# A graph-transformer layer: key comparisons written into the attention, projection by channels into its final tile, residual and self loops added by POOL

### What does this kernel compute?

```python
edge_index = jnp.stack([src, dst])
xn = _layernorm(x, axis=-1)
x = x + gnn(xn, edge_index) + mix(xn)      # mix: attention with 8 heads, then @ Wo.T + bo
x = x + ffn(_layernorm(x))
# gnn: agg(h) = segment_sum(w[:, None] * h[dst], src), w = dinv[src] * dinv[dst], self loops included
h = agg(xn @ W1 + b1)
h = relu(batch_norm(h))
h = agg(h @ W2 + b2)
```

### What does the change do?

Of the key chunks, 13 are compared before the attention and 7 (56 columns) in it, one column to a step in steps 4 to 19 of each head pair, in half chunks of four with loads of their own. All four head pairs are written out in place of the loop. The zero fill is interleaved with the first scatter, and the first four scatters use copies 0 and 1 alone. The inverse of the softmax sums, the split of Wo into a high and a low part, and the last pair's sum are cut into pieces and partly put into the last pair. The projection runs channel by channel over four blocks of nodes, ACT moves it straight into `ACC`, and all tiles but the last are normalised ahead of the counts. POOL adds the identity to each finished block of counts, and later x and bo to `ACC`. `rsqrt` has one operation less, and its last link is left to the caller.

```diff
-        KEY_QK = [0, 2, 3, 5, 6, 8, 9, 10, 11]
+        KEY_QK = [0, 1, 2, 2, 3, 4, 4, 5, 5]
+        KEY_FULL = KEY_V + KEY_QK[-1]
+        COPY_OF = [0, 1, 0, 1] + [(2, 0, 1)[c % 3] for c in range(EC - 4)]
...
-            sp.wait_ge(o_sum, NPAIR)
+            sp.wait_ge(o_sum, NPAIR - 1)
...
-            for c in range(0, 64):
+            for m in range(5):
+                fill(m)
+            scatter(0)
+            fill(5)
+            for c in range(1, 64):
                 scatter(c)
...
-            gp.wait_ge(xr_b, NB)
+            gp.wait_ge(const_done, 1)
             for b in range(NB):
+                gp.wait_ge(ct_ready, b + 1)
+                nc.gpsimd.tensor_tensor(CTR[b][:, blk(b)], CTR[b][:, blk(b)].bitcast(F32), ident[:, :],
+                                        ALU.add).then_inc(ct_self, 1)
+            gp.wait_ge(xr_in, 16 * (NB + 1))
+            for b in range(NB):
+                n = P if b < NB - 1 else LAST
                 gp.wait_ge(wo_out, b + 1)
-                nc.gpsimd.tensor_tensor(ACC[:, b, :], ACC[:, b, :], WT[:, b % 2, :], ALU.add).then_inc(acc_done, 1)
+                nc.gpsimd.tensor_tensor(ACC[0:n, b, :], ACC[0:n, b, :], XR[0:n, b, :], ALU.add).then_inc(xr_add, 1)
+            for b in range(NB):
+                gp.wait_ge(xr_add, b + 1)
+                nc.gpsimd.tensor_tensor(ACC[:, b, :], ACC[:, b, :], bo_all[:, :], ALU.add).then_inc(acc_done, 1)
...
-                if b >= 2:
-                    act.wait_ge(acc_done, b - 1)
-                nc.scalar.activation(WT[:, b % 2, :], PS[:, b % 4 + 4, :], ACT.Copy).then_inc(wo_out, 1)
+                nc.scalar.activation(ACC[:, b, :], PS[:, b % 4 + 4, :], ACT.Copy).then_inc(wo_out, 1)
...
             def att_steps(p):
                 for i in range(2 * NB):
                     neg_step(p, i)
-                    if first(p) and i == 1:
-                        V.memset(ACC[:, NB - 1, :], 0.0).then_inc(x_pad, 1)
-                    if first(p) and 3 <= i < 3 + KCOLS:
-                        compare_last(i - 3)
-                    if first(p) and i == 3 + KCOLS:
-                        ve.wait_ge(key_cmp, NKC)
-                        index_keys(NKC - 1)
+                    k = 4 * HALF * p + i - 4
+                    if 4 <= i and k < EC - KEY_FULL * KCOLS:
+                        compare_late(k)
+                        if k % KCOLS == KCOLS - 1:
+                            ve.wait_ge(key_part, 2 * (k // KCOLS + 1))
+                            index_keys(KEY_FULL + k // KCOLS)
...
-                    if first(p) and i >= NB:
-                        if i == NB:
-                            ve.wait_ge(xr_in, 16 * (NB + 1))
-                        V.tensor_tensor(ACC[:, i - NB, :], ACC[:, i - NB, :], bo_all[:, :], ALU.add).then_inc(xr_b, 1)
...
-            att_steps(0)
-            with ve.Fori(1, NPAIR) as p:
+            for p in range(NPAIR):
                 att_steps(p)
...
-                V.tensor_tensor(c[2][:, blk(b)], c[2][:, blk(b)], ident[:, :], ALU.add)
                 V.tensor_tensor(c[0][:, :], c[0][:, :], c[1][:, :], ALU.add).then_inc(ct_sum, 1)
...
                 if b == 7:
-                    ve.wait_ge(acc_done, NB)
                     ve.wait_ge(r_ps, NPAIR * NT)
...
             counts(*C_PARTS[0])
-            for p in range(NPAIR):
-                normalise(2, p)
-                if p > 0:
-                    normal_low(2, p - 1)
-            normal_low(2, NPAIR - 1)
+            normalised(2)
             roots(0)
...
-            project(0, 6)
-            spread_sums(2)
-            project(6, NB)
-
+            for c in range(KC):
+                pe.wait_ge(on_lo, c + 1)
+                for b in range(4):
+                    project_part(b, c)
+                if c == 1:
+                    spread_sums(1)
+            for b in range(4, 8):
+                pe.wait_ge(on_lo, 2 * NPAIR)
+                pe.wait_ge(wo_out, b - 3)
+                for c in range(KC):
+                    project_part(b, c)
+                if b == 4:
+                    spread_sums(2)
...
-                pe.wait_ge(ct_ready, b + 1)
+                pe.wait_ge(ct_self, b + 1)
```

More of the change, by code:

```diff
@@ L51, in gps_layer @@
     KCOLS = 8
+    HALF = KCOLS // 2
     ZW = 1280
@@ L129, in gps_layer @@
         key_eq = at("key_eq", 166, [P, KCOLS, EP], BF16)
-        key_late = at("key_late", 110, [P, KCOLS, EP], BF16)
-        krow_late = at("krow_late", 116, [P, KCOLS * EP], F32)
+        key_half = at("key_half", 154, [P, HALF, EP], BF16)
+        krow_half = [at(f"krow_half{r}", 150 + 2 * r, [P, HALF * EP], F32) for r in range(2)]
         krow = [at(f"krow{r}", 168 + 4 * r, [P, KCOLS * EP], F32) for r in range(2)]
@@ L218, in gps_layer @@
         krow_in = [sem(f"krow_in{r}") for r in range(2)]
-        krow_last = sem("krow_last")
+        krow_half_in = [sem(f"krow_half_in{r}") for r in range(2)]
+        key_part = sem("key_part")
         key_cmp = sem("key_cmp")
@@ L264, in gps_layer @@
         xr_in = sem("xr_in")
-        xr_b = sem("xr_b")
+        xr_add = sem("xr_add")
         wo_ps = sem("wo_ps")
@@ L270, in gps_layer @@
         ct_sum = sem("ct_sum")
+        ct_self = sem("ct_self")
         ct_ready = sem("ct_ready")
@@ L318, in gps_layer @@
         KEY_V = 8
-        KEY_QK = [0, 2, 3, 5, 6, 8, 9, 10, 11]
-        CL_SET = [0, 1, 2, 3, 4, 0, 1, 2, 0, 1]
-        IDX_CHUNKS = [0, 1, 2] + list(range(4, NKC + 1, 2))
+        KEY_QK = [0, 1, 2, 2, 3, 4, 4, 5, 5]
+        KEY_FULL = KEY_V + KEY_QK[-1]
+        CL_SET = [0, 1, 2, 3, 4, 0, 1, 4, 0, 1]
+        IDX_CHUNKS = [0, 1, 2, 4, 6, 8, 10, 12] + list(range(13, NKC + 1))
+        COPY_OF = [0, 1, 0, 1] + [(2, 0, 1)[c % 3] for c in range(EC - 4)]
         C_PARTS = [(0, 4), (4, 7), (7, NB)]
@@ L391, in _ @@
                 sp.dma_start(d[1, blk(pr), :], QL[j % 2][:, :].bitcast(F32)).then_inc(qk_out[j % 2], 16)
-                for n in range(KEY_V + KEY_QK[j] + 2, min(KEY_V + KEY_QK[j + 1] + 2, NKC - 1)):
+                for n in range(KEY_V + KEY_QK[j] + 2, min(KEY_V + KEY_QK[j + 1] + 2, KEY_FULL)):
                     load_keys(n)
@@ L402, in _, with load_half @@
             sp.wait_ge(qk_out[1], 32 * NPAIR)
-            sp.wait_ge(w_lo, 4)
-            last_rows = key_flat[(NKC - 1) * KCOLS * EP:NKC * KCOLS * EP]
-            sp.dma_start(krow_late[:, :], row_bcast(last_rows)).then_inc(krow_last, 16)
+            def load_half(n):
+                if n >= 2:
+                    sp.wait_ge(key_part, n - 1)
+                first_key = KEY_FULL * KCOLS * EP + n * HALF * EP
+                sp.dma_start(krow_half[n % 2][:, :],
+                             row_bcast(key_flat[first_key:first_key + HALF * EP])).then_inc(krow_half_in[n % 2], 16)
             load_stack(1, 1, 0)
@@ L408, in _ @@
             load_stack(1, 1, 1)
+            load_half(0)
+            load_half(1)
             sp.wait_ge(s_ready, 3)
             load_values(1, 1)
[L412 to L419, removed]
             sp.wait_ge(s_ready, 9)
             sp.dma_start(WO_RAW[:, :, :], w_view(WoT)).then_inc(wo_in, 16)
-            with sp.Fori(1, NPAIR) as p:
+            for p in range(1, NPAIR):
+                load_half(4 * p - 2)
                 for s in range(2):
@@ L428, in _ @@
                         load_stack(p * 2 + s, s, half)
+                        if (s, half) == (0, 1):
+                            load_half(4 * p - 1)
+                        if (s, half) == (1, 0) and 4 * p + 1 < 2 * (NKC - KEY_FULL):
+                            load_half(4 * p + 1)
                     sp.wait_ge(av_done, (p - 1) * NB + (s + 1) * (NB // 2))
                     load_values(p * 2 + s, s)
+                    if s == 0 and 4 * p < 2 * (NKC - KEY_FULL):
+                        load_half(4 * p)
             sp.wait_ge(av_done, NG // 2)
-            sp.wait_ge(o_sum, NPAIR)
+            sp.wait_ge(o_sum, NPAIR - 1)
             for r in range(NCOPY):
-                sp.wait_ge(scat_done[r], 16 * len(range(r, EC, NCOPY)))
+                sp.wait_ge(scat_done[r], 16 * COPY_OF.count(r))
             for b in range(NB):
                 n = CL_SET[b]
+                if b == 4:
+                    sp.wait_ge(o_sum, NPAIR + NT - 1)
                 if n in CL_SET[:b]:
@@ L491, in _, with fill @@
                              zeros[0:1, 0:P]).then_inc(dump_out, 16)
-            for r in range(NCOPY):
+            def fill(m):
+                r, k = m // FILLS, m % FILLS
                 rows = c_dram[r][0:CSIZE, :].rearrange("(p c k) a -> p c (k a)", p=P, k=ZW)
                 n = CSIZE // (P * ZW * FILLS)
[L495 to L500, removed]
+                if m >= 2:
+                    gp.wait_ge(fill_out[m % 2], 16 * (m // 2))
+                gp.dma_start(rows[:, k * n:(k + 1) * n, :],
+                             zeros[:, None, :].to_broadcast([P, n, ZW])).then_inc(fill_out[m % 2], 16)
             def scatter(c):
+                r = COPY_OF[c]
```

(175 more changed lines are left out.)

40 lines of the change are left out of this document (21 added, 19 removed).

### What did one profiled run look like?

The page is one execution under the profiler, slowest core; times in us unless marked ns, Lnnn a source line. Parts: engine busy times, 40 slices in busy tenths (PEclk is TensorE's granted clock), DMA queues, the critical chain, the costliest instruction groups (busy, mean ns, idle before and its releaser), DMA issues.

```text
span 698.4 us, 10982 instructions
## 1 busy us (share of the span) xinstructions
PE 635.8 (91%) x3731; PEld 549.3 (79%) x3731; DVE 524.0 (75%) x1208; ACT 365.1 (52%) x592; POOL 353.6 (51%) x198
## 2 busy tenths in 40 slices
PE   2989799997999999999999999793679998999897
PEld 2867588896989989998999899562567887888774
DVE  6876877646999998889888988732992776555575
ACT  3231334335888888988898889621312243200450
POOL 3136788534678887878787888885120000000000
PEclk9999989997999999999999999977799999999999
DMA  8999879998972727272727211117550000200004
GB/s 311 384 391 255 192 160 308 295 260 205 258 122 35 121 33 120 35 127 25 121 32 133 19 1 2 2 1 235 217 188 1 1 0 1 68 1 1 0 1 147
DMA packets 103212, 83.95 MB, mean 120 GB/s; under 512 B 70349, under 2 KB 81119, under 8 KB 103174
## 3 DMA queue, kind: packets, MB, share of 16 engines
q1 hardware_dynamic: 33826, 72.54, 35.2%
q0 software_dynamic: 68672, 10.23, 13.1%
q10 hardware_dynamic: 676, 0.69, 0.3%
HBM read 54.85 MB, written 28.24 MB: 119 GB/s over the span
## 4 chain that ended last, share of the span: by engine, by line
POOL 31%; DMA 30%; PE 18%; issue 9%; DVE 8%; ACT 1%; SPq 1%; POOLq 0%; ACTq 0%
POOL count_scratch L512 30%; DMA count_scratch<-key_val,key_idx 23%; PE PS L1490 7%; DMA count_scratch<-zeros 4%; PE PS L1460 2%; PE PS L1540 2%; PE PS L1424 2%; PE PS L1246 2%; DMA wraw<-in_L_gnn_W_dram 1%; DVE ctr L1048 1%; DMA cl<-count_scratch 1%; SPq L442 1%; DVE cl L1038 1%; DVE G L1080 1%; DVE ln_st L1084 1%
## 5 line engine op out<-in xcount | busy, mean ns | idle before, releaser
L512 POOL DMA_INDIRECT count_scratch<-key_val,key_idx x160 | 326.4, 2040 | 100.2 <-DMA count_scratch<-key_val,key_idx 54.8
L937 DVE TENSOR_SCALAR_CACHE_REDUCE sn<-PS,negr 128x1250 f32<-128x1250 f32 x80 | 121.5, 1519 | 30.4 <-PE PS L1321 30.2
L610 ACT ACTIVATE pr<-sn,negmax 128x1250 f32<-128x1250 f32 x80 | 107.0, 1337 | 10.0 <-DVE sn L937 9.5
L1321 PE MATMUL PS<-ks,qs 128*128 128x512 f32 (+1 forms) x480 | 108.0, 361 | 3.9 <-DVE sn L937 3.8
L1334 PE MATMUL PS<-ident,pr 128*128 128x128 f32 x800 | 103.7, 275 | 2.4 <-DVE pt1l L945 1.8
L1334 PEld LDWEIGHTS PS<-ident,pr 128*128 128x128 f32 x800 | 89.7, 142 | 9.6 <-DVE pt1l L945 3.7
L1321 PEld LDWEIGHTS PS<-ks,qs 128*128 128x128 f32 x480 | 80.7, 194 | 16.3 <-DVE sn L937 5.3
L620 ACT ACTIVATE pt1h<-PS 128x512 fp32r<-128x512 f32 x80 | 55.2, 702 | 17.9 <-PE PS L1334 16.5
L620 ACT ACTIVATE pt0h<-PS 128x512 fp32r<-128x512 f32 x80 | 55.6, 703 | 16.0 <-PE PS L1334 14.3
L945 DVE TENSOR_TENSOR pt1l<-PS,pt1h 128x512 fp32r<-128x512 f32 x80 | 62.2, 817 | 1.8 <-ACT pt1h L620 1.8
L945 DVE TENSOR_TENSOR pt0l<-PS,pt0h 128x512 fp32r<-128x512 f32 x80 | 62.1, 817 | 0.2 <-ACT pt0h L620 0.2
(11 more groups left out here) (216 smaller groups left out, 1283.2 us busy)
## 6 DMA issues: line engine op xcount, KB each, us to landing
qs<-q_scratch SPq DMA_DIRECT2D x16, 640.0 KB, 6.0
count_scratch<-zeros POOLq DMA_DIRECT2D x6, 1600.0 KB, 13.0
cl<-count_scratch SPq DMA_DIRECT2D x30, 320.0 KB, 5.5
krow<-key_scratch SPq DMA_DIRECT2D x19, 500.0 KB, 6.1
v_scratch<-VV SPq DMA_DIRECT2D x10, 512.0 KB, 6.6
ks<-k_scratch SPq DMA_DIRECT2D x16, 320.0 KB, 6.9
vs<-v_scratch SPq DMA_DIRECT2D x8, 640.0 KB, 3.9
count_scratch<-key_val,key_idx POOLq DMA_INDIRECT x160, 4.2
```

What stands on the lines that cost most here:

```text
L512: nc.gpsimd.indirect_dma_start(out=c_dram[r], out_offset=bass.IndirectOffsetOnAxis(ap=key_idx[0:EP, c:c + 1], axis=0), in_=key_val[0:EP, c ...
L610: nc.scalar.activation(PR[i % 2][:, 0:T], SN[i % 2][:, :], ACT.Exp, scale=-1.0, bias=negmax[:, i % 2:i % 2 + 1], accum_out=rowsum[:, bass. ...
L937: V.tensor_scalar(SN[i % 2][:, :], ps_flat[:, 0:T], negr[:, bass.ds(g, 1)], None, ALU.mult, ALU.min, accum_out=negmax[:, i % 2:i % 2 + 1]) ...
L1321: last = MM(PS[:, t, 0:w], QS[s][:, part, blk(i % NB)], KS[s][:, c0:c0 + w], start=part == 0, stop=part == 1)
```

### How long did it take before?

| | |
|---|---|
| Median of 3 runs | 694.49 us (694.49 to 705.85) |
| Profiled execution, own time | 700.1 us |
| Span of its profile | 698.4 us |
| PE busy | 635.8 us (91%) |
| DVE busy | 524.0 us (75%) |
| ACT busy | 365.1 us (52%) |
| POOL busy | 353.6 us (51%) |

### What was expected?

The prediction took the scatters' end and the path from counts to scaled features to bound the kernel, not the attention. Earlier count loads 7, that path 7 and shorter roots 2 summed to 16 us: 678 us, range 664 to 690.

### What happened to the run time?

The kernel now needs 1.4% less time.

The changed kernel takes 685.25 us (683.87 to 686.42, 4 runs) against 694.49 us: a ratio of 0.9862, 95% interval 0.9837 to 0.9888. On another chip it took 688.36 us against 698.65 us, 0.9867 (0.9829 to 0.9904). The forecast was 678 us, in a range of 664 to 690. The ratios compare executions in the faster of two states, and leave out the few in the slower one, which the medians include.

A forecast was written before the change was run, and what follows sets the result against it.

The forecast's parts named there:

- The scatters end last and set the time: After the attention: the scatters' end and the path from counts to scaled features set the time, not the attention.
- Less key traffic beside the projections: Query and key projections, where DMA is full: fewer key rows loaded there give perhaps 4 us.
- Late key rows hold up the scatters in the attention: In the attention: the key rows now loaded there cost 2 us of the scatters' gain.
- The feared case: Fourteen half-chunk loads each hold up scatters about 2 us, POOL's later additions stretch DVE: about 700 us; no separate chance given.
- Interleaved fills: Start of the scatters: first four on two copies, filled earlier; about two scatters move ahead of the fill wait, 5 us.
- The comparisons cost next to nothing in the attention: Attention steps on DVE: 48 further columns compared there; 1 us allowed, given back by the first pair's removed bias additions.
- Seven us less from the counts to the features: Count loads to first scaled features: normalising, identity additions and stretched operations leave DVE's 33.2 us, less POOL's identity step: 7 us.
- two from the shorter roots: Over the whole kernel: the shorter roots give about 2 us.
- the later additions of x and bo: POOL's later additions were claimed to lie beside PE work; no term in the sum.
- the forecast of 16 us: Whole kernel: total saving forecast, the sum 7 + 7 + 2 us.
- its first 7 us: Scatters' side: the count loads should begin about 7 us earlier.
- the likelier of the forecast's outcomes: Whole kernel: faster by over 2%, chance 0.60, against 0.35 for within 2% and 0.05 for slower by over 2%.

### Why was the prediction right, and where its terms were wrong?

**The main cause.** The kernel became about 9 us faster (694.49 to 685.25 us; 698.65 to 688.36 us on another chip) because the 160 scatters that build the edge counts end earlier, and the loads of the counts wait for them. Those loads began at 476.45 and 476.25 us in two traces before and at 458.47 and 464.43 us in two after; what follows them got no shorter (222.0 and 221.9 us before, 224.6 and 220.7 us after). In the kernel before, the last eight scatters left out, with nothing else changed, took 15.0 us off the time (683.65 against 698.65 us). With the changed kernel's 48 late key columns put back ahead of the attention, 6.6 us of its 10.3 us were lost (694.94 against 688.36 us). What the rest of the change adds is open.

**The scatters end last and set the time: right before, a near thing after.** In every trace of a kernel with all its scatters the count loads begin 3.8 to 4.3 us after the start of the last one, as here before:

```profile
472.62 1.99 POOL L512 DMA_INDIRECT count_scratch<-key_val,key_idx  x1 [0.30 <-issue]
...
476.45 34.58 SPq L442 DMA_DIRECT2D cl<-count_scratch  x30
```

In the changed kernel the attention's own path is about as long: in the first trace after it leads the chain of waits (PE 75%), in the other the scatters do (POOL 30%).

**Less key traffic beside the projections, "perhaps 4 us": right in kind, too small.** Six key chunks of 500 KB are no longer loaded while queries and keys are projected. The lines are those of the kernel before, then of the changed one: POOL's waits from 60 to 220 us (us, times), and its stretch from 100 to 140 us (length, POOL busy and operations, PE's clock, DMA share, GB/s):

```profile
  DMA count_scratch<-key_val,key_idx: 41.7, 17
...
100.00:140.00 40.00, 28.02 (x14) 0.96 0.98 299
...
  DMA count_scratch<-key_val,key_idx: 25.3, 15
...
100.00:140.00 40.00, 33.21 (x17) 1.00 0.82 234
```

So POOL waited 41.7 us before and 25.3 us after, and 14 scatters fitted into these 40 us before, 17 after. A scatter to a copy waits for the former one to that copy, and with three copies that one must land within three issues of 2.3 us, or 6.9 us; from 60 to 220 us half of them took longer than 7.0 us from issue to landing before, longer than 5.9 us after. From 60 to 220 us the kernel before issued 54 scatters, the changed one 60. At 2.5 us apiece, as in the attention, six scatters are 15 us. The five traces with the chunks early have 54 to 56 scatters in that stretch, the five with them late 59 or 60. With only the chunks put back, the last scatter started 4.5 us later and the kernel took 6.6 us more. The Trainium skill, "DMA: Bandwidth & Descriptors", section "Issuing engines are not separate DMA queues", says that DMAs of the scalar, sync and gpsimd engines run on the same 16 DMA engines and interleave; the scatters' waits for each other's landing agree with that: 35.9 to 42.1 us in that stretch in the traces with the chunks' loads early, 24.2 to 32.3 us with them late.

**Late key rows hold up the scatters in the attention by "2 us": right.** From the start of the 65th scatter to that of the last it was 232.0 us before (240.64 to 472.62) and 234.0 us after (220.66 to 454.68); with the key chunks early it was 230.6 to 232.0 us in four traces, with them late 232.8 to 235.7 us in five. The feared case, in which each of the fourteen half-chunk loads holds them up by 2 us, did not come.

**Interleaved fills, "5 us": wrong.** With fills and copies alone put back the kernel took 687.26 us against 688.36 us. The first scatter did go out at 37.7 instead of 46.4 us, but the fourth waited 5.32 us for an earlier one to land, since only two copies were in use; 5 scatters were out by 60 us instead of 4, where two ahead were forecast. Beside the early key loads they may count for more: there the last scatter started at 465.1 us with the new fills and copies and at 471.4 us with the old ones, but in single traces on two chips, and the times do not show it.

**The comparisons cost next to nothing in the attention: right.** The forecast allowed 1 us for them, given back by additions that left. A step with one takes 3.43 us, as before; from the first step's start to the last's it is 277.8 us instead of 276.0 us. A step that also adds a pair's two halves, in which DVE has no idle time left, grew from 4.31 to 4.59 us.

**Seven us less from the counts to the features, two from the shorter roots: wrong.** The forecast had the last normalising of the attention's heads, the identity additions and some stretched operations leave DVE's work behind the count loads. From the start of these loads to the end it was 222.0 and 221.9 us in two traces before, 224.6 and 220.7 us in two after. Two things ate it. First, the last normalising did not leave: DVE still does it behind the first four counts, in 3.15 us as before (477.32 to 480.47 us), and half of the projection hangs on it: the row below, from the changed kernel's chain of waits, is PE's projection of the last blocks, which ends at 493.8 us, 4.2 us after the first scaled features were begun. The forecast counted DVE's share and not PE's.

```profile
478.28 15.48 PE PS L1452 x60
```

Second, the later additions of x and bo were taken to lie beside PE work at no cost. POOL's additions of bo stretched four small operations of the batch norm from 0.16 to 1.2 us each, 4.2 us. With these additions held back until the batch norm was over, PE's stage behind it took 28.9 us instead of 33.0 us (29.4 us before). That is about what the stage ahead had gained: PE multiplies the counts with the first features in 51.1 us in both traces after (first start to last start), where it took 53.8 and 55.4 us before. No run isolates the shorter roots.

**Left out of the forecast: the earlier wait for key rows.** Comparing each chunk one block of nodes earlier puts the attention's start back by 4.9 us in the trace (164.0 against 159.1 us). With that alone undone the attention began 6.4 us earlier, the count loads did not, and PE waited 10.48 instead of 2.44 us at the last normalising; the kernel took 688.44 us, 0.9817 of before against 0.9862, with intervals that overlap. So it costs little here, while the scatters end about as late as the attention's path.

So the forecast of 16 us was too large by about 7: its first 7 us were 12 to 18 in the traces, its other 9 came to nothing. That the time fell into the range is in part luck, as the two errors point in opposite ways; the likelier of the forecast's outcomes, over 2% faster, did not come (1.4%). How much of the 9 us belongs to the projection by channels and the rest of the change is not settled: with all of the scatters' side put back (key chunks, fills and copies) the kernel was still 1.2% faster than before (0.65 to 1.8%), though its one traced execution, of 700.2 us, showed no gain; with only the key chunks put back it was 0.4% faster, in an interval that reaches zero (to 0.8%).

### What carries over to other kernels?

Where one chain of small DMAs sets the end, look for what loads beside it, not only for its first and last link: moving 3 MB of other loads out of the stretch in which it waits was worth more than starting it earlier. A path that gets shorter by one engine's share is worth nothing until the next engine on it is counted too. Work moved to an idle engine is free only if its time slot is free for the engines beside it.

### What did the runs show of the hardware?

While POOL adds two 128x512 tiles, DVE operations on two columns in SBUF take up to 1.2 us instead of 0.16 us, with one input (1.22 us) as with two (1.20 and 1.21 us). That is about as long as one addition of POOL: its ten of x take 12.44 us. In the same stretch DVE's operations with an input in PSUM kept their time: three take 1.61 to 1.62 us together, before as beside POOL. The Trainium skill, "GPSIMD Engine Reference", section "Specifications", says that GpSimd shares its SBUF interfaces with VectorE and contends with DVE instructions that have two SBUF inputs or run in a 2-port mode; the trace agrees for the two-input operations, at 1.20 and 1.21 us. Whether the one-input operation ran in such a mode no run shows.
